# A step list of its own for ScalarE in an unrolled attention and feed-forward kernel: PSUM emptying one tile place lower

**Profiler page.** The page is one execution under the profiler, slowest core; times in us unless marked ns, Lnnn a source line. Parts: engine busy times, 40 slices in busy tenths (PEclk is TensorE's granted clock), DMA queues, the critical chain, the costliest instruction groups (busy, mean ns, idle before and its releaser), DMA issues.

```text
span 3019.2 us, 88294 instructions
## 1 busy us (share of the span) xinstructions
PE 2728.0 (90%) x36160; PEld 1083.0 (36%) x36160; DVE 2805.7 (93%) x5659; ACT 2734.7 (91%) x5028; POOL 897.4 (30%) x1195
## 2 busy tenths in 40 slices
PE   5989998999989999899998998988989898898987
PEld 2323343334433334343343333333323333332333
DVE  4999999999999999999999999999999999999996
ACT  2999898998999989999898989999999999999997
POOL 3332323323233232331323323232331323233232
PEclk8999999999999999999999999999999999999999
DMA  8223341233412334123331233423223342323332
GB/s 224 54 45 66 57 100 33 52 74 57 90 40 52 77 57 86 42 51 79 58 83 40 52 83 71 85 49 73 54 61 79 71 85 51 73 53 62 76 71 57
DMA packets 155254, 205.53 MB, mean 68 GB/s; under 512 B 34529, under 2 KB 88289, under 8 KB 154722
## 3 DMA queue, kind: packets, MB, share of 16 engines
q1 hardware_dynamic: 154594, 199.37, 31.9%
q0 software_dynamic: 256, 0.52, 0.1%
HBM read 46.66 MB, written 25.17 MB: 24 GB/s over the span
## 4 chain that ended last, share of the span: by engine, by line
PE 32%; DVE 29%; SPq 17%; issue 8%; ACT 8%; POOL 4%; DMA 2%; POOLq 0%; ACTq 0%; DVEq 0%
DVE exp_ring L656 24%; SPq L374 17%; PE ring L770 11%; PE ring L833 9%; PE o_acc L847 9%; ACT exp_ring L580 5%; PE ring L892 2%; DMA kq_stack<-kq_parts 1%; POOL kq_rest L361 1%; POOL kq_parts L365 1%; DVE w_xn L726 1%; ACT w_xn L592 1%; POOL kq_parts L359 1%; POOL kq_parts L363 1%; PE ring L869 1%
## 5 line engine op out<-in xcount | busy, mean ns | idle before, releaser
L580 ACT ACTIVATE exp_ring<-exp_ring,neg_max 128x1024 f32<-128x1024 f32 x2048 | 2344.0, 1146 | 217.1 <-DVE exp_ring L656 209.3
L656 DVE TENSOR_SCALAR_CACHE_REDUCE exp_ring<-ring 128x1024 f32<-128x1024 f32 x2048 | 2407.2, 1216 | 134.7 <-PE ring L833 128.5
L833 PE MATMUL ring<-kq_stack 128*32 128x512 bf16 x16384 | 1155.8, 384 | 161.2 <-DVE exp_ring L656 58.4
L847 PE MATMUL o_acc<-exp_ring,v_scaled 128*32 128x512 f32 x8224 | 1078.9, 600 | 66.0 <-POOL v_scaled L513 41.9
L833 PEld LDWEIGHTS ring<-kq_stack 128*32 128x32 bf16 x16384 | 400.9, 96 | 1089.1 <-issue 338.8
L513 POOL TENSOR_TENSOR v_scaled<-v_now,exp_rsums 128x64 f32<-128x64 f32 x513 | 153.3, 299 | 1708.0 <-DVE exp_rsums L671 1697.8
L580 ACT ACTIVATION_READ_ACCUMULATOR exp_ring<-exp_ring,neg_max 128x1 f32 x2048 | 381.9, 186 | 0.0
L847 PEld LDWEIGHTS o_acc<-exp_ring,v_scaled 128*32 128x32 f32 x8224 | 249.1, 111 | 296.6 <-POOL v_scaled L513 72.1
L770 PE MATMUL ring<-ffn_wo_wowff,o_T 128*32 128x256 f32 x4352 | 258.9, 380 | 3.5 <-DVE exp_ring L656 2.1
L770 PE MATMUL ring<-xn_T,ffn_wqkv 128*32 128x512 f32 x2112 | 256.9, 606 | 3.0 <-DVE exp_ring L656 1.9
L359 POOL TENSOR_TENSOR kq_parts<-kq_stage,zero 128x512 bf16<-128x512 f32 x130 | 143.2, 1101 | 251.3 <-ACT kq_stage L610 149.6
(11 more groups left out here) (102 smaller groups left out, 1298.3 us busy)
## 6 DMA issues: line engine op xcount, KB each, us to landing
kq_stack<-kq_parts SPq DMA_DIRECT2D x2072, 64.0 KB, 2.4
x_post<-x_slots SPq DMA_DIRECT2D x17, 1024.0 KB, 5.7
x_prep<-x_slots SPq DMA_DIRECT2D x16, 1024.0 KB, 8.4
x_slots<-x_post SPq DMA_DIRECT2D x8, 1024.0 KB, 5.6
out<-x_post SPq DMA_DIRECT2D x8, 1024.0 KB, 4.7
x_prep<-in_L_attn_x SPq DMA_DIRECT2D x1, 1024.0 KB, 5.6
exp_ring<-in_L_attn_w_qkv SPq DMA_DIRECT2D x1, 512.0 KB
kq_stack<-kq_parts POOLq DMA_DIRECT2D x8, 64.0 KB, 3.9
```

Source lines behind the costliest of these rows:

```text
L580: nc.scalar.activation(e, e, ACT.Exp, bias=negmax[:, i % NM:i % NM + 1], scale=-1.0, accum_out=sums[:, g % EG, c:c + 1]).then_inc(exp_done, 1)
L656: nc.vector.tensor_scalar(E[:, (g % EG) * HQ + c, :].rearrange("p (b n) -> p b n", b=NB), ps, -1.0, None, ALU.mult, ALU.min, accum_out=neg ...
L833: last = mm(ps[k:k + COLS, n, :], kq[:, 0, c, j * P + k:j * P + k + COLS], kq[:, 1, c, n * BANK:(n + 1) * BANK], start=True, stop=True)
L847: last = mm(O[32 * c:32 * c + 32, n, :], vsc[a][:, g % EG, c, :], E[:, (g % EG) * HQ + c, n * BANK:(n + 1) * BANK], start=(a == 0 and j == ...
```

**Timings so far.**

| what | value |
|---|---|
| median of 3 runs | 3022.5 us (3019.59 to 3023.07) |
| the profiled execution's own time | 3021.01 us |
| its span in the trace | 3019.2 us |
| TensorE matmul busy | 2728.0 us (90%) |
| VectorE busy | 2805.7 us (93%) |
| ScalarE busy | 2734.7 us (91%) |
| GpSimd busy | 897.4 us (30%) |
| mean granted TensorE clock | 0.983 |

**Task.**

```python
def ffn(x):                                   # 16 heads of 16
    q, k, v = heads(x @ Wq), heads(x @ Wk), heads(x @ Wv)
    scores = einsum('bqd,bkd->bkq', q, k) / sqrt(256)
    attn = softmax(scores, axis=-1)
    z = einsum('bkq,bkv->bqv', attn, v)       # heads joined again
    z = l2_normalize(z @ Wo)
    z = l2_normalize(z @ Wff)
    return gelu(z)

def attn(x):                                  # linear, 8 heads
    q, k, v = split(x @ w_qkv.T + b_qkv)
    return (q @ k.T @ v) @ w_o.T + b_o

x = x + 0.5 * ffn(layernorm(x))
x = x + attn(layernorm(x))
x = x + 0.5 * ffn(layernorm(x))
```

**Change tried.** Each engine gets its list from its own call of `section_steps`, which lowers the place of the kinds named in `lead`. `lead` is empty for all engines but ScalarE, where `qk`, `u`, `xt`, `xt2` and `gram` have 1.0. So ScalarE takes such a step ahead of the exp that it used to follow: for place 73.3, behind the exp of tile 72 and not behind that of tile 73. TensorE's order, its slots and the lists of the other engines stay as they were, and the counts that semaphores wait for are worked out from each engine's own list.

```diff
-    def section_steps(places, tiles, prep, post):
+    def section_steps(places, tiles, prep, post, lead):
         placed = []
 
         def put(place, *step):
-            placed.append((place % TILES, len(placed), step))
+            placed.append(((place - lead.get(step[0], 0)) % TILES, len(placed), step))
...
-    prologue = section_steps(PLAIN, False, True, False)
-    linear_body = section_steps(WITH_LINEAR, True, True, True)
-    plain_body = section_steps(PLAIN, True, True, True)
-    epilogue = section_steps(PLAIN, False, False, True)
+    LEAD = {"pe": {}, "act": {"qk": 1.0, "u": 1.0, "xt": 1.0, "xt2": 1.0, "gram": 1.0}, "dve": {}, "pool": {}}
+    prologue = {e: section_steps(PLAIN, False, True, False, LEAD[e]) for e in LEAD}
+    linear_body = {e: section_steps(WITH_LINEAR, True, True, True, LEAD[e]) for e in LEAD}
+    plain_body = {e: section_steps(PLAIN, True, True, True, LEAD[e]) for e in LEAD}
+    epilogue = {e: section_steps(PLAIN, False, False, True, LEAD[e]) for e in LEAD}
...
             def part(steps, p, linear):
-                slot, rank = slots_of(steps), ranks(steps)
-                for step in steps:
+                slot, rank = slots_of(steps), ranks(steps["act"])
+                for step in steps["act"]:
```

More of the change, by code:

```diff
@@ L316, in av_count @@
             return START + p * GROUPS + g + 3
-        LAST_SLOTS = [("last",) + s for s in linear_body if s[0] in PSUM_STEPS][-SLOTS:]
-        assert LAST_SLOTS == [("last",) + s for s in plain_body if s[0] in PSUM_STEPS][-SLOTS:]
-        assert LAST_SLOTS[0][1] == prologue[-1][0] == "v"
+        LAST_SLOTS = [("last",) + s for s in linear_body["pe"] if s[0] in PSUM_STEPS][-SLOTS:]
+        assert LAST_SLOTS == [("last",) + s for s in plain_body["pe"] if s[0] in PSUM_STEPS][-SLOTS:]
+        assert LAST_SLOTS[0][1] == prologue["pe"][-1][0] == "v"
         for steps in (prologue, linear_body, plain_body):
-            assert len([s for s in steps if s[0] in PSUM_STEPS]) % SLOTS == 0
+            assert len([s for s in steps["pe"] if s[0] in PSUM_STEPS]) % SLOTS == 0
         def slot_done(p, rank, step):
@@ L328, in slot_done @@
                 kind = step[1]
-                return before(p, kind) - PER[kind] + 1 + ranks(linear_body)[step[1:]]
+                return before(p, kind) - PER[kind] + 1 + ranks(linear_body["pe"])[step[1:]]
             return before(p, step[0]) + rank[step] + 1
@@ L334, in slots_of @@
             had = {} if steps is prologue else dict(enumerate(LAST_SLOTS))
-            for s in steps:
+            for s in steps["pe"]:
                 if s[0] in PSUM_STEPS:
@@ L476, in part @@
             def part(steps, p, linear):
-                rank = ranks(steps)
-                for step in steps:
+                rank = ranks(steps["pool"])
+                for step in steps["pool"]:
                     kind, i, r = step[0], index(step), rank[step]
@@ L643, in part @@
             def part(steps, p, linear):
-                slot, rank = slots_of(steps), ranks(steps)
-                for step in steps:
+                slot, rank = slots_of(steps), ranks(steps["dve"])
+                for step in steps["dve"]:
                     kind, i, r = step[0], index(step), rank[step]
@@ L813, in part @@
             def part(steps, p, linear):
-                slot, rank = slots_of(steps), ranks(steps)
-                for step in steps:
+                slot, rank = slots_of(steps), ranks(steps["pe"])
+                for step in steps["pe"]:
                     kind, i, r = step[0], index(step), rank[step]
```

**Outcome.** The changed kernel takes 3015.99 us (median of 18 runs, 3004.61 to 3023.1), the kernel before in the same comparison 3023.41 us (18 runs, 3019.59 to 3032.88). The profiled execution after took 3017.08 us; its span is 3015.3 us for 3019.2 us.

What follows compares the result with a forecast made beforehand. The prediction took no engine alone as the bound: TensorE, VectorE and ScalarE run nearly even, busy 90%, 93% and 91%. Its terms were 3022.5 - 30 + 12 = 3004.5 us, predicted as 3004 us, range 2976 to 3032.

Steps and rivals of the forecast that it cites:

- Step 1: TensorE's 81.0 us of waits for PSUM slots that ScalarE empties late (projections, u, transposes) fall by about 60 us.
- Step 2: Of the about 60 us of TensorE waits removed, a half, 30 us, reaches the end of the kernel.
- Step 3: ScalarE now can stand before slots TensorE or VectorE has not finished, an exp held up behind: 12 us given back.
- feared slower case: Each of 320 ScalarE steps waits 0.15 us for its fill, 48 us of exp held up: 3048 us; slower chance 0.21.

**Why the prediction was right, and which term was off.**

**The outcome.** The change makes the kernel 0.33% faster, 3023.41 to 3015.99 us. The forecast was 3004 us from 3022.5 us, a gain of 18 us, in a range of 2976 to 3032 us: right in direction and inside the range, with a gain about twice as large as the measured one (10 us by the ratio, 7.4 us between the medians).

**The main cause.** TensorE really stood in front of PSUM slots that ScalarE emptied late, and an emptying one exp earlier ends most of that (81.0 us of waits became 26.5 us). What it gained was then largely held back by GpSimd, which the change does not touch: TensorE needs GpSimd's scaled values for its products with the values, and they lie in GpSimd's list behind a projection's split that waits for a stacking DMA. With GpSimd's two splits placed lower, the same change of ScalarE's order is worth 30.7 us (3002.93 to 2972.2 us). In the phases without linear attention it is worth 22.2 us then (1208.2 to 1185.9 us), and nothing as the kernel stands in the profiled pair (1224.3 to 1224.9 us). About 8 us of the 22.2 us is busy time of VectorE, the rest idle time; as the kernel stands VectorE is busy 7.8 us less too, but idle 9.0 us more.

**Step 1, waits of TensorE for ScalarE fall by about 60 us: right.** Those for the projections went from 51.8 to 26.5 us, those of u from 18.7 us to none, those of the transposes from 10.5 us to none. Together 81.0 to 26.5 us, a fall of 54.5 us.

**Step 2, half of it reaches the end, 30 us: mis-sized, and this is the step that failed.** About 10 us did. The half was a guess, taken from one place where VectorE had tiles in stock and lost nothing. It should have been asked for each stretch what TensorE meets next. The eight phases with linear attention and the others differ:

- In the phases without linear attention it meets GpSimd. TensorE came earlier to the products with the values and waited longer for the scaled values there, 36.1 us for 23.1 us before. GpSimd's wait for the DMA ends 10.6 to 14.9 us behind the start of a half phase in the changed kernel and 11.1 to 13.5 us before: it comes no earlier for the earlier emptying. After some of the longer waits TensorE ran at 1.2 GHz for a while; two halves of the same kind took 82.79 us (wait 1.37 us, granted clock 1.00) and 87.04 us (3.10 us, 0.94). The profile before had the sign of it: 41.9 us of TensorE's waits were for scaled values, and 101.7 us of GpSimd's for the DMA.
- In the phases with linear attention it meets VectorE, busy with its own work. TensorE's longest waits, 3.12 us in each of eight phases, stand beside VectorE's residual sum (a pair of instructions, 2.35 us) and layer norm statistics. With only that projection emptied earlier, TensorE waited 8.7 us less and the kernel took the same time (ratio 1.0002, 0.9990 to 1.0015). VectorE then ran dry 4.7 us less behind these waits, but its residual sums took 6.75 us longer, because GpSimd's split now started beside the first of each pair. With only that projection put back in the changed kernel, TensorE waited 10.2 us more and the time did not rise (3012.03 us; these phases 1516.1 us, with the whole change 1516.8 us). So about 9 us of the 25 us by which the waits for projections fell brought nothing in the end; what they would be worth without the longer sums, at most 4.7 us, no run separates. Emptying u alone earlier makes these phases as short as the whole change does.

**Step 3, 12 us given back because exps stand behind fills not yet finished: not borne out.** ScalarE does wait at new places: 13.6 us for the second transposes (2.1 before), 11.9 us for the Gram matrix (2.7), 8.8 us for the projections (4.3), 8.5 us for VectorE's copy of u. But its wait for VectorE's tiles fell from 209.3 to 188.1 us, so for most of this it would have stood anyway, and VectorE's wait for exps ahead of a reciprocal rose only from 13.6 to 16.4 us. With GpSimd's splits placed lower the whole change gained 30.7 us; that this is the 30 us of step 2 with nothing given back is chance, as the half was a guess, but it leaves little room for a loss by exps held up. What such exps cost by themselves was not measured. The feared slower case, 3048 us by exps held up, did not come.

**What stays open.** In the phases with linear attention the whole change is worth 5.1 us (1521.9 to 1516.8 us), and with u alone in its new place they are as short (1516.8 us), though TensorE waited for u there only 1.5 us. It arises in the first 27 tiles of the first half of each such phase, among which the steps of u lie. Why was not found. The half phases without linear attention vary within one trace (second halves of the same kind took 82.8 to 87.1 us in the changed kernel), so that one profiled pair does not say whether a few microseconds were gained there; of the 7 to 10 us in the times, 5 us in the other phases leave 2 to 5 us for them.

**What to carry to other kernels.**

Sum a wait as a gain only after asking, stretch by stretch, what that engine meets next and when that comes. If the next releaser is a DMA whose time does not move, the engine only arrives earlier and waits longer, and a list that puts small urgent steps (here 0.29 us of scaled values) behind a step that waits for a DMA is the thing to change first: placing two splits of GpSimd lower was worth 0.77% by itself, and with them lower the new order of ScalarE gained three times as much (30.7 us for 10 us). Compare cut pieces of the span (here half phases, from one of VectorE's copies of the attention output to the next) and not only totals: nearly equal totals of TensorE's waits (268.9 and 266.5 us) hid a gain of 5.1 us in one kind of phase and none in the other. And look at what an earlier step starts on a third engine: an emptying moved forward by one exp made GpSimd's split run into VectorE's residual sum.

**What the runs showed of the hardware.**

**TensorE's clock.** The granted clock dropped behind some of TensorE's waits of 1.9 to 4.2 us, not behind all: eight products with the values took 1.94 us behind a wait of 1.87 us and 1.06 us behind one of 2.83 us, so the length of the wait alone does not decide. Behind a wait of 3.10 us eight products with the values and then sixteen matmuls of a tile took 1.93 us each, for 1.03 to 1.05 us elsewhere, near the factor of two between 1.2 and 2.4 GHz. By the Trainium skill, page "TensorE: Matmul & The Clock Gate", section "What's actually happening", a clock gate sets the array to half or full rate by how busy it has been of late; the trace agrees on the two rates, with the 1.93 for 1.03 us. With most of the waits for scaled values gone, the runs also agree among themselves: 2972.12 to 2972.64 us over four runs, for 3004.61 to 3023.1 us over 18 of the changed kernel. That the clock made the larger spread is not shown.

**VectorE and GpSimd hold each other up.** When GpSimd's split starts beside the first of VectorE's two residual sums, the pair takes 3.19 us for 2.35 us, and the first two GpSimd instructions of the split 1.98 and 2.02 us for the 1.04 and 1.16 us that are usual. Started beside the second sum, as in the kernel before, only the first GpSimd instruction is longer (1.99 us), and the pair keeps its 2.35 us. The same shift of the splits in time also gave something: in the phases without linear attention two normalising steps of VectorE that ran as a pair took 1.61 us before and 0.90 us after, once in each of seven phases (5 us of VectorE); alone such a pair takes 0.71 us. By the Trainium skill, page "SBUF — State Buffer", section "SBUF: two separate sides", the two engines share a pair of ports, and a GpSimd instruction and a VectorE instruction of certain kinds, those with two SBUF inputs among them, take it under an exclusive lock that the instruction which comes first keeps to its end. The trace agrees: before, the pair of 1.61 us began at 2167.81 while a GpSimd instruction ran from 2167.74 to 2168.91; after, it began at 2158.93 with 0.38 us left of that instruction, and took 0.90 us. Moving a step of a third engine by one exp was enough to change both. The lines of the two timelines, before:

```profile
2167.74 1.17 POOL L365 TENSOR_TENSOR kq_parts<-kq_rest,kq_parts 128x512 bf16<-128x512 f32 x1
```
```profile
2167.81 1.61 DVE L704 TENSOR_SCALAR x_prep<-x_prep,bn_mv,rstd 128x256 f32<-128x256 f32 x2
```

and after:

```profile
2158.14 1.17 POOL L366 TENSOR_TENSOR kq_parts<-kq_rest,kq_parts 128x512 bf16<-128x512 f32 x1
```
```profile
2158.93 0.90 DVE L705 TENSOR_SCALAR x_prep<-x_prep,bn_mv,rstd 128x256 f32<-128x256 f32 x2
```
